# Two mixtures of experts over 79 and 39 routed tiles in place of 80 and 40

## What was changed

The number of routed tiles is no longer rounded up to make all tiles even in number. `bound` gives 79 for the first mixture and 39 for the second, and with the dense tiles there are 95 and 39 tiles in all, from 96 and 40. With 8 turns a pass, `skewed` then writes out 15 turns straight, from 8. Where a switch lies inside the loop at a turn that is no whole number of passes away, it writes out 8 more, so TensorE and SyncE have 23 straight turns in the first mixture. The waits at the end on the four store buffers count the stores of each buffer. All tensors whose width is the number of routed tiles become one column narrower.

```diff
@@ class MoE
-        bound = (B * T * top + experts * (P - 1)) // P
-        self.tiles = bound + (bound + dense * NT) % 2
+        self.tiles = (B * T * top + experts * (P - 1)) // P
@@ skewed
     peeled = max(depth + 2, unroll)
     peeled += (n - peeled) % unroll
+    if pause_at is not None and pause_at > peeled and (pause_at - peeled) % unroll:
+        peeled += unroll
     cut = peeled if pause_at is None else peeled + max(pause_at - peeled, 0) // unroll * unroll
@@ stage_experts, SyncE
                 for k in range(R):
-                    sp.wait_ge(s_out[k], 16 * (N // R))
+                    sp.wait_ge(s_out[k], 16 * len(range(k, N, R)))
```

## The program it belongs to

```python
# layer 0: 16 experts, 4 chosen per token, inner size 128, and one shared expert
topk_idx, topk_weight = _gate(x, gate_w, e_bias)
g = jnp.einsum('th,eih->eti', x, gate_proj)
u = jnp.einsum('th,eih->eti', x, up_proj)
inter = jax.nn.silu(g) * u
expert_out = jnp.einsum('eti,ehi->eth', inter, down_proj)
sel = expert_out[topk_idx, jnp.arange(T)[:, None]]
y = jnp.einsum('tkh,tk->th', sel, topk_weight)
shared_out = jax.nn.silu(sg) * su @ shared_down_w.T
return y + shared_out

# layer 1: 8 experts, 2 chosen per token, inner size 512
weights, ids = jax.lax.top_k(flat @ Wr.T, K)
weights = jax.nn.softmax(weights, axis=-1)
h = jnp.einsum('nc,efc->nef', flat, W1)
val, gate = (h[..., :F], h[..., F:])
act = val * jax.nn.silu(gate)
expert_outputs = jnp.einsum('nef,ecf->nec', act, W2)
out = jnp.einsum('nec,ne->nc', expert_outputs, router_weights)
```

## The kernel as it stood

| quantity | value |
|---|---|
| median of three runs | 1234.51 us |
| lowest and highest | 1230.09 and 1236.46 us |
| time of the profiled execution | 1235.14 us |
| its span in the profile | 1233.4 us |
| busy share of PE, DVE, POOL, ACT | 79%, 48%, 46%, 35% |
| mean granted TensorE clock | 0.904 of full speed |
| tiles of the first mixture | TensorE's line 1890 on the shared weights, from 528.5 to 721.9 us |
| tiles of the second mixture | TensorE's line 1890 on the second weights, from 978.7 to 1209.3 us |

### Profiler output for the unedited kernel

The page is one execution under the profiler, slowest core; times in us unless marked ns, Lnnn a source line. Parts: engine busy times, 40 slices in busy tenths (PEclk is TensorE's granted clock), DMA queues, the critical chain, the costliest instruction groups (busy, mean ns, idle before and its releaser), DMA issues. The chain is left out here.

```text
span 1233.4 us, 17022 instructions
## 1 busy us (share of the span) xinstructions
PE 974.0 (79%) x4852; PEld 616.3 (50%) x4853; DVE 587.5 (48%) x1393; ACT 433.3 (35%) x979; POOL 567.2 (46%) x703
## 2 busy tenths in 40 slices
PE   2468888887589969589999946887874399999994
PEld 2223343343367756366666633555554156666663
DVE  5344555553477748812222226888783522222231
ACT  2125555546145448444444421221220122222221
POOL 0424444433145530504444437777741546566652
PEclk9758988989699978679999988999996599999998
DMA  4325332320100012024444444322213512322333
GB/s 154 95 88 198 80 77 75 85 71 2 38 10 23 17 61 103 18 86 132 128 130 134 128 134 133 107 87 80 70 43 119 201 33 45 51 45 43 47 43 89
DMA packets 61224, 101.84 MB, mean 83 GB/s; under 512 B 12176, under 2 KB 50000, under 8 KB 60496
## 3 DMA queue, kind: packets, MB, share of 16 engines
q1 hardware_dynamic: 45152, 71.23, 18.1%
q0 software_dynamic: 15872, 29.54, 11.8%
q10 hardware_dynamic: 144, 0.38, 0.1%
HBM read 70.44 MB, written 32.57 MB: 84 GB/s over the span
## 5 line engine op out<-in xcount | busy, mean ns | idle before, releaser
L1971 DVE COPY el_hT<-el_h 128x128 f32<-128x128 f32 (+1 forms) x136 | 55.7, 410 | 310.8 <-PE el_h L1921 310.8
L1796 POOL DMA_INDIRECT el_xg<-rows_l,FROM x120 | 115.2, 960 | 126.8 <-PE el_x L1903 113.1
L1890 PE MATMUL el_gu<-gate_up_sb_l,el_xT 128*128 x320 | 146.9, 603 | 1.8 <-ACT el_xT L1943 1.8
L1937 ACT ACTIVATE el_sil<-el_gu 128x128 f32<-128x128 f32 (+1 forms) x136 | 50.5, 372 | 229.9 <-PE el_gu L1890 229.9
L590 ACT ACTIVATE sa_pT<-sa_ps_unit 128x512 f32<-128x512 f32 (+1 forms) x176 | 93.3, 557 | 98.8 <-PE sa_ps_unit L461 98.7
L1890 PE MATMUL el_gu<-shared_weights,el_xT 128*128 x384 | 110.9, 412 | 11.3 <-issue 7.6
L649 DVE CUSTOM_DVE_ANT_0 sa_masked<-sa_ps_s,sa_mask 128x384 bf16<-128x384 f32 (+1 forms) x128 | 76.5, 622 | 65.3 <-PE sa_ps_s L446 63.7
L331 POOL TENSOR_SCALAR_AFFINE_SELECT sa_pT<-sa_pT 128x256 f32<-128x256 f32 (+1 forms) x96 | 46.3, 485 | 103.9 <-ACT sa_pT L590 103.0
L1890 PEld LDWEIGHTS el_gu<-shared_weights,el_xT 128*128 128x128 f32 x384 | 66.5, 193 | 49.4 <-issue 44.1
L1890 PEld LDWEIGHTS el_gu<-gate_up_sb_l,el_xT 128*128 128x128 f32 x320 | 58.7, 193 | 61.7 <-issue 61.7
L932 POOL TENSOR_TENSOR x_ex<-x_ex,x_rden 128x1024 f32<-128x1024 f32 x32 | 60.9, 1903 | 60.0 <-DVE x_rden L928 60.0
(11 more groups left out here) (235 smaller groups left out, 1872.1 us busy)
## 6 DMA issues: line engine op xcount, KB each, us to landing
sorted_y_l<-el_yg SPq DMA_DIRECT2D x96, 128.0 KB, 2.5
split_keys<-sa_parts SPq DMA_DIRECT2D x16, 384.0 KB, 2.5
sa_stack<-split_keys SPq DMA_DIRECT2D x32, 192.0 KB
shared_weights<-gate_up_l SPq DMA_DIRECT2D x1, 4352.0 KB, 13.1
sa_stack<-split_keys SPq DMA_DIRECT2D x32, 128.0 KB
rows_l<-x_xn SPq DMA_DIRECT2D x32, 128.0 KB, 1.7
shared_weights<-down_l SPq DMA_DIRECT2D x8, 512.0 KB, 3.9
down_sb_l<-down_l SPq DMA_DIRECT2D x1, 2176.0 KB, 8.4
```

What stands on the lines that cost most here:

```text
L1796: nc.gpsimd.indirect_dma_start(xg[:, t % R, :], None, g.rows[m.name], bass.IndirectOffsetOnAxis(ap=g.FROM[:, t - first:t - first + 1], axi ...
L1890: last = nc.tensor.matmul(gu_ps[r % 2][:, n:n + w], xT[:, r % 2, c, :], gate_up[:, e_mid, c, n:n + w], start=c == 0, stop=c == CC - 1)
```

## Forecast, written ahead of the run

TensorE was taken to set the pace in both mixtures once the rows arrive. The terms 5.8 + 1.9 + 1.6 + 0.3 = 9.6 us were to be saved, some perhaps lost to spread; forecast 1225.5 us, range 1218 to 1232 us.

## On the chip

The change makes the kernel slower, by 0.8%.

What follows compares the result with a forecast made beforehand.

Steps and rivals of the forecast that it cites:

- the price of a pass of the first mixture's loop: First mixture's loop: a pass takes 16.09 us, 8 turns of 1.90 us and about 0.8 us at the loop's turn.
- 0.3 us in the one-hot steps: One-hot steps ahead of the tiles, 2.93 us each, paced by GpSimd: one column less gives 0.04 us a step over eight.
- TensorE stands only at the turn of its loop: First mixture: once the rows arrive TensorE sets the pace, idle only at the loop's turn, for 0.78 us.
- Two passes fewer, 1.6 us: First mixture: 9 passes in place of 11, so two idle stands at the loop's turn fall away, 1.6 us.
- One turn of the second mixture, 5.8 us: Second mixture: TensorE runs without idle time, so one lost tile removes a turn of 5.82 us.
- One turn of the first mixture, 1.9 us: First mixture: one lost tile removes a turn of 1.90 us; straight turns seem to cost no more than looped ones.
- The way to the other side that it named: One-hot steps: odd rows make them half as long again, 11.7 us, kernel about 1237 us; slower by over 0.5%: chance 0.05.

## Review

### Why the prediction was wrong

The step that failed is the price of a pass of the first mixture's loop. The forecast took a pass to cost some 0.8 us of idle time after the change as before, so that two passes fewer were a gain of 1.6 us. The nine passes that were left cost 21.8 us of idle time, where the eleven of before had cost 7.6 us, and some of them ran at a lower clock besides.

The forecast was 1225.5 us, 9.6 us less than the profiled execution of before, from 5.8 us for a turn of the second mixture, 1.9 us for a turn of the first, 1.6 us for two passes of the loop that fall away, and 0.3 us in the one-hot steps. The measured time was 1243.96 us, outside the range of 1218 to 1232 us and on the other side.

The main cause is one load of ten numbers, of 4 bytes each, at the start of each pass of the first mixture's loop. TensorE takes the numbers of the experts from a table with 3 words of padding ahead, and the turn at which the loop begins sets where in the table the load begins. With an odd number of tiles the straight part grew so that the loop began at turn 23 in place of a multiple of 8. The load then began at word 23, 31, ... of the table, off a boundary of 16 bytes, where it had begun at word 8, 16, ... TensorE stood some 2.45 us at a pass instead of 0.78 us.

With one word more of padding ahead of the table, and nothing else changed, the kernel took 1226.61 us; with one word less in the kernel before, all tiles kept, it took 1255.74 us against 1231.01 us. In the kernel after, loads that began at words 25 and 26 left TensorE idle for 23.1 us in the nine passes, as slow as from word 23, and loads that began at word 28 for 7.3 us, as fast as from word 24. The traces of the kernel after and of the one with one word more of padding show the size: from the first matmul of gate and up to the next to last tile's down product, the first mixture takes 721.18 - 528.51 = 192.7 us with the load on the boundary, and 740.67 - 528.88 = 211.8 us off it. Of these 19.1 us, 14.4 us are idle time at nine passes (21.8 against 7.4 us), and the rest fits four passes that ran at a mean granted clock of 0.90 to 0.92 and took 1.1 to 1.3 us longer each.

Point by point:

- **"TensorE stands only at the turn of its loop": right as to the place, wrong as to the price.** The prediction read 0.78 us of idle time at a pass as fixed. It was the price of a turn of the loop whose load happened to lie on a boundary. The prediction didn't follow the number of the loop's first turn to the address of the load.
- **Two passes fewer, 1.6 us: half of that.** With 24 turns written out straight in the kernel before, and all else kept, TensorE's idle time at the passes fell from 7.6 to 6.8 us, and the time showed no difference (ratio 0.9989, [0.9968, 1.0010]). The first pass behind straight turns had cost only 0.15 us before, so a pass is not worth 0.8 us everywhere. With 79 routed tiles, the load on its boundary and the passes begun at turn 23, TensorE also stands 0.1 us longer at most passes, 0.86 us; what makes that difference was not tried.
- **One turn of the second mixture, 5.8 us: right.** Its line of gate and up took 224.5 us after and 230.6 us before. Its loop starts at turn 15, so its load is off the boundary too, but no idle time of the kind shows there. With the word more of padding that load begins at word 16, on the boundary, and the tiles take just as long: 1197.37 - 993.67 = 203.70 us for 35 turns, and 1215.15 - 1011.45 = 203.70 us off the boundary. Why the load costs nothing there is not shown.
- **One turn of the first mixture, 1.9 us: borne out once the load is set right.** With the load on the boundary the stretch of 192.7 us is 2.1 us shorter than the 194.8 us of before (723.27 - 528.51): 1.9 us for the turn, 0.8 us for the passes, less 0.6 us for the longer stand at each (7.4 against 6.8 us).
- **The way to the other side that it named, odd widths of 79 and 39 that slow the one-hot steps: did not happen.** A step took 2.90 us with 79 columns and 2.93 us with 80, so the gain of 0.3 us over eight steps came out about as forecast. The steps were said to be paced by GpSimd; that was misread, as GpSimd waits 0.76 us a step for VectorE, which has no idle time.

So without the load the change is worth about what the two mixtures show, 2.1 + 5.8 = 7.9 us of 9.6 us. Between the two profiled executions, the kernel with one word more of padding gained 8.4 us of span (1233.4 against 1225.0 us). Between medians it gained 4.4 us, at a ratio of 0.9962 with an interval of [0.9944, 0.9979], that is 2.6 to 6.9 us. What takes the difference of some 3 us stays open. The work ahead of the tiles differs by as much from one profiled execution to the next: TensorE began the first tile's gate and up between 526.0 and 528.5 us in the three kernels with 80 routed tiles and between 528.5 and 530.7 us in the five with 79. The difference stands before the one-hot steps already, at the end of the first attention. Whether the change costs something there, or only the spread of the runs shows, one profiled execution of each kernel can't tell.

The strongest rival cause was code: the loop lies further down in the program, behind 23 straight turns, and a branch back might have had to fetch it. With the code in the same place and the load on its boundary the stand was 0.86 us, and the DMA queues of the kernel after show a single packet of instructions over the eight passes from 576 to 724 us:

```profile
q8 instruction: 1, 0.02, 0.1%
```

The Trainium skill says in "Runtime: NRT & Kernel Launch", section "Instruction fetch mechanics", that a taken branch whose target lies outside the current window of two pages forces a fetch of that page. This case shows no such stall at the passes. Another rival is not tried apart: the table grows by a word with the padding, and what lies behind it in memory could shift. Within a pass nothing shows it, as TensorE is busy 15.10 us in a pass at full clock with the load on the boundary and off it.

The stand itself was 2.2 to 2.7 us at a pass with the load off the boundary in the kernel after, the branch included, and 0.6 to 0.9 us with the load on it. The load has no record in the trace, so its duration is not seen, only the idle time, which changes with the load's address. The same section of the Trainium skill puts a load of registers, there from HBM, at about 200 ns a register. By that, an estimate, ten registers take 2.0 us; the trace lies near it off the boundary and well under it on the boundary, and the measurement decides.

As for the clock, passes with stands of 0.86 us kept a granted clock of 1.00, and four of the eight passes behind stands near 2.5 us lost a tenth of it on average. "TensorE: Matmul & The Clock Gate" of the Trainium skill, section "The HAM clock gate (the "warmup" mystery)", says that TensorE has two states, 1.2 and 2.4 GHz, and goes to the lower one when idle. The trace agrees as far as it shows this.

### What to carry to other kernels

When a count that sets a loop's start changes, follow it into every address that is computed from it, a load of loop indices or table entries into registers above all: here one word of padding was worth about 15 us, as the kernel was 11.0 us slower than before without it and 4.4 us faster with it. Idle time marked "issue" at the start of a loop's pass waits for nothing that the profile shows; here it grew from 0.8 to 2.45 us with the address of one load. Where a load of several words stands there, try a padding of the table that puts its start on a multiple of 16 bytes. Look at the first row of a loop's pass, and not only at the turns inside it: the turns had the same length in both kernels, and the whole loss stood ahead of them and in the lower clock behind it.

### What the runs showed of the hardware

- In the kernel with 79 routed tiles, a load of ten 4-byte words from on-chip memory into TensorE's registers left TensorE idle for 0.6 to 0.9 us at a pass when it began on a multiple of 16 bytes from the table's start (words 24 and 28), and for 2.2 to 2.7 us when it began 4, 8 or 12 bytes past one (words 25, 26 and 23). The branch and the arithmetic of the pass are in these figures. In the kernel before it was 0.6 to 0.8 us from words 16, 24, ... and, with one word less of padding, 2.4 to 2.5 us from words 15, 23, ...; only the first pass of the loop cost less, 0.15 and 1.73 us. Loads of other lengths were not tried at a pass.
- From the fourth straight turn on, with a load of a single word for each expert's number, TensorE showed no idle time at 1.91 us a turn.
- Stands of some 2.5 us between stretches of 15.1 us of TensorE's work came with a lower granted clock in four of eight passes (0.90 to 0.92 on average over the pass, 1.1 to 1.3 us more). With stands of 0.65 to 0.87 us the clock stayed at 1.00 in every pass.
